# Smaller last routing units, anchor experts two at a time, and the shared expert summed at the end

**Trace summary.** How to read it: one execution, slowest core, us unless ns; L and a number is a source line. 1 busy time by engine, 2 the same in 40 slices (tenths; PEclk the granted TensorE clock), 3 DMA queues, 4 the chain that set the end, 5 groups by cost and what they waited for, 6 DMA issues and landing times.

```text
span 1844.0 us, 30532 instructions
## 1 busy us (share of the span) xinstructions
PE 1524.5 (83%) x11023; PEld 1173.2 (64%) x11023; DVE 922.2 (50%) x2618; ACT 549.3 (30%) x1385; POOL 504.6 (27%) x499
## 2 busy tenths in 40 slices
PE   7668887489999997449997899979850789999987
PEld 4445676389999996226564455555540456899976
DVE  6364666522112112997753356757564312466644
ACT  4203332112122221001111245464541112566630
POOL 1011000021111102423222111062547122566654
PEclk9889999689999998679998799999985955899988
DMA  7766877398989982899998000010114664555566
GB/s 204 206 204 232 317 306 310 149 362 323 333 324 327 334 317 81 190 227 222 222 223 169 13 12 1 12 64 25 63 55 150 236 205 142 148 170 171 170 218 234
DMA packets 174550, 353.67 MB, mean 192 GB/s; under 512 B 12560, under 2 KB 136480, under 8 KB 168128
## 3 DMA queue, kind: packets, MB, share of 16 engines
q1 hardware_dynamic: 153184, 297.72, 52.3%
q0 software_dynamic: 16752, 45.88, 7.1%
q10 hardware_dynamic: 4464, 8.13, 1.5%
HBM read 197.50 MB, written 154.18 MB: 191 GB/s over the span
## 4 chain that ended last, share of the span: by engine, by line
PE 48%; DVE 16%; POOL 7%; issue 4%; DMA 4%; ACT 2%; POOLq 0%; DVEq 0%; ACTq 0%; SPq 0%
PE bank L140 48%; DVE arena L140 16%; POOL arena L140 3%; POOL ys L140 2%; ACT arena L140 2%; POOL xs L140 1%; DMA arena<-in_banka 1%; DMA arena<-ys,arena 1%; DMA xs<-arena 1%; DMA arena<-in_bank 0%; POOL xsa L140 0%; DMA xsa<-arena 0%; DMA arena<-ys 0%; DMA ys<-arena 0%; DMA arena<-xd,arena 0%
## 5 line engine op out<-in xcount | busy, mean ns | idle before, releaser
L140 PE MATMUL bank<-arena 128*128 128x128 f32 (+7 forms) x11023 | 1524.5, 330 | 306.7 <-DVE arena L140 218.0
L140 PEld LDWEIGHTS bank<-arena 128*128 128x128 f32 (+4 forms) x11023 | 1173.2, 177 | 657.6 <-issue 279.2
L140 ACT ACTIVATE arena<-bank 128x512 f32<-128x512 f32 (+4 forms) x671 | 284.5, 456 | 885.5 <-PE bank L140 848.5
L140 POOL TENSOR_TENSOR arena<-arena 128x512 f32<-128x512 f32 (+4 forms) x140 | 149.7, 1069 | 722.1 <-DVE arena L140 603.4
L140 ACT ACTIVATE arena<-bank,arena 128x256 f32<-128x256 f32 (+3 forms) x530 | 221.9, 455 | 267.4 <-PE bank L140 206.4
L140 DVE TENSOR_TENSOR arena<-bank,arena 128x128 f32<-128x128 f32 (+5 forms) x375 | 137.6, 381 | 156.0 <-PE bank L140 87.0
L140 POOL DMA_INDIRECT ys<-arena x158 | 162.1, 1026 | 170.9 <-ACT arena L140 156.9
L140 DVE TENSOR_SCALAR arena<-bank,arena 128x128 f32<-128x128 f32 (+1 forms) x204 | 65.1, 380 | 273.4 <-PE bank L140 273.4
L140 DVE COPY arena<-bank 128x256 f32<-128x256 f32 (+2 forms) x157 | 81.1, 528 | 181.3 <-PE bank L140 181.3
L140 POOL DMA_INDIRECT arena<-xd,arena x47 | 44.5, 947 | 286.7 <-PE bank L140 257.3
L140 DVE TENSOR_SCALAR arena<-arena 128x256 f32<-128x256 f32 (+9 forms) x301 | 95.0, 344 | 44.4 <-POOL arena L140 34.3
(11 more groups left out here) (22 smaller groups left out, 151.9 us busy)
## 6 DMA issues: line engine op xcount, KB each, us to landing
arena<-in_bank SPq DMA_DIRECT2D x47, 2052.0 KB, 8.9
xs<-arena SPq DMA_DIRECT2D x32, 2193.0 KB, 30.4
xsa<-arena SPq DMA_DIRECT2D x16, 2193.0 KB, 10.3
arena<-kd SPq DMA_DIRECT2D x16, 1024.0 KB, 10.8
arena<-xs SPq DMA_DIRECT2D x127, 129.0 KB, 2.2
arena<-ys SPq DMA_DIRECT2D x16, 896.0 KB, 5.8
arena<-in_bank SPq DMA_DIRECT2D x8, 1536.0 KB, 10.1
arena<-in_banka ACTq DMA_DIRECT2D x31, 256.0 KB, 2.7
```

Source lines behind the costliest of these rows:

```text
L140: ins = fn(*a, **kw)
```

**Timings so far.**

| What | Value |
|---|---|
| time, median of 3 | 1852.69 us |
| profiled execution, own time | 1845.84 us |
| its span | 1844.0 us |
| PE busy | 1524.5 us (83%) |
| DVE busy | 922.2 us (50%) |
| ACT busy | 549.3 us (30%) |
| POOL busy | 504.6 us (27%) |
| mean DMA rate | 192 GB/s |
| chain that ended last | PE 48%, DVE 16%, POOL 7% |

**Reference program.**

```python
    x = _layernorm(x + _L1_xattn_ref(ctx_1024, x, ...), axis=-1)
    x = _layernorm(x + _L1_ffn_ref(x, ...), axis=-1)

        # inside _L1_ffn_ref: 2048 tokens, 32 experts of width 128, 16 anchors of width 64
        _, topidx = jax.lax.top_k(masked, TOP_K)                      # 6 experts of two groups
        tw = tw / (tw.sum(-1, keepdims=True) + 1e-20) * ROUTED_SCALE
        routed = jnp.einsum('te,teh->th', cw, eo)                     # silu(x Wg) * (x Wu) @ Wd
        shared = jax.nn.silu(x @ shared_w_gate) * (x @ shared_w_up) @ shared_w_down
        lg = topidx[:, 0] // (E // L)                                 # one anchor per token
        anchor = jnp.einsum('tl,tlh->th', acw, ao)
        out = routed + shared + ANCHOR_ALPHA * anchor
```

**Patch.** The 16 batches are chosen in units of 4, 4, 3, 2, 2, 1 in place of 4, 4, 4, 3, 1, with three sets of buffers. The weight and destination pairs come ready in a table `wd`, so ScalarE copies them, and VectorE has no part in `place`. The last unit's placing comes ahead of the barrier. The first four loads of expert weights start ahead of the barrier, as soon as the attention buffers are free. The first half of the shared expert runs at the end of the attention stage and its product stays in `XT`; its second matmul accumulates in the final sums. Anchor tiles run in pairs: 32 tiles, the two tiles' weights on halves of TensorE's rows or columns, one Silu and one product for both, and weights asked for one step earlier, with eight slots in place of seven.

```diff
-UNITS = ((0, 4), (4, 4), (8, 4), (12, 3), (15, 1))
+UNITS = ((0, 4), (4, 4), (8, 3), (11, 2), (13, 2), (15, 1))
+ROOMS = (0, 0, 0, 1, 0, 2)
-NTA = 31
+NTA = 32
...
-            reuse = 0 < u < len(UNITS) - 1
+            older = [w for w in range(u) if ROOMS[w] == ROOMS[u]][-1:]
...
-                hc = A(a.activation, view(b, 0, [[ROWX, 6], [1, 256]]), view(xg, 256 * c, [[0, 6], [1, 256]]), ACT.Copy, w=[hx, *w])
-                copied[c0 + c] = hc
-                V(v.tensor_copy, view(b, 256, [[ROWX, 6]]), tw6[:, 6 * (c0 + c):6 * (c0 + c) + 6], w=w, free=True)
-                hd = V(v.tensor_scalar, view(b, 257, [[ROWX, 6]]), cc("slot", 4, 6), 896.0 * (c0 + c), None, ALU.add, free=True)
+                A(a.activation, view(b, 0, [[ROWX, 6], [1, 256]]), view(xg, 256 * c, [[0, 6], [1, 256]]), ACT.Copy, w=[hx, *w])
+                hc = A(a.activation, view(b, 256, [[ROWX, 6], [1, 2]]), view(wd, 14 * (c0 + c), [[2, 6], [1, 2]]), ACT.Copy, w=[ht])
...
+        def early():
+            yield
+            S.wait((T.sem, T.n), (V.sem, V.n), (A.sem, A.n), (G.sem, G.n))
+            for i in range(4):
+                load_experts()
+
+        pipeline(items + [nothing() for _ in range(3)] + [early(), post_f(*last)] + [nothing() for _ in range(5)] + [shared(g) for g in range(4)])
+        for _ in placing[-1]:
+            pass
+        barrier()
...
+        def anchors(i):
...
+            two = (2 * i, 2 * i + 1)
...
+            for n in two:
+                wt, ww = aring.get()
+                E = S if n % 4 == 3 else A
+                ws.append((wt, E.dma_at(exps[0:1, n:n + 1], 15, 128, wt[:, 0:ROWA], ins["banka"], wl[n % 8], w=[ra["h"], *ww])))
...
+            for u in range(2):
+                for j in range(2):
+                    for k, (wt, _) in enumerate(ws):
+                        h = mm(bank(bk)[64 * k:64 * k + 64, u * 128:(u + 1) * 128], wt[:, (2 * u + j) * 64:(2 * u + j) * 64 + 64], xt2[:, k * 256 + j * 128:k * 256 + (j + 1) * 128], j == 0, j == 1,
+                               sig=(u == 1 and j == 1))
...
+            hs = [mm(bank(got[k][0])[:, 0:256], hb[64 * k:64 * k + 64, 0:128], wt[64 * k:64 * k + 64, 256:512], True, True, sig=True) for k, (wt, _) in enumerate(ws)]
...
             mm(bank(bk)[:, 0:256], ident, xx, True, False)
+            mm(bank(bk)[:, 0:256], XT[:, c * 128:(c + 1) * 128], wsd, False, False)
```

More of the change, by code:

```diff
@@ L50 @@
 for _n, _w in (("ident", 128), ("tri", 128), ("ones", 128), ("iota", 128), ("iota128", 16), ("tok", 16),
-               ("part", 1), ("mask", 2), ("mhalf", 16), ("less", 16), ("later", 16), ("cos", 64), ("sin", 64), ("slot", 10)):
+               ("part", 1), ("mask", 2), ("mhalf", 16), ("less", 16), ("later", 16), ("cos", 64), ("sin", 64)):
     CST[_n] = (_at, _w)
@@ L1219, in build @@
         limit[0] = 53200
-        top[0], limit[0] = 45776, 53200
+        top[0], limit[0] = 45216, 53200
         XB = Slots([alloc(6 * ROWX) for _ in range(2)])
-        tw6 = alloc(96)
+        wd = alloc(224)
+        h_wd = S.dma(s.dma_start, wd, ins["wd"], Lane(sem()))
         def chooser(nb):
@@ L1243, in build @@
         h_s1, h_sa = [], []
-        top[0], limit[0] = marks[3], 45776
+        top[0], limit[0] = marks[3], 45216
         ctxb = Slots([alloc(1024)])
@@ L1409, in half_f @@
             yield
-        ranked, scored = {}, {}
+        ranked, scored, placed = {}, {}, {}
         def choose_f(u, c0, nb, hx):
-            sc_, sb_, gs8, gs, cmp_, cmp2, gmask, mx1, mi1, id6, OH6h, OHA, big6, twn, ida, at1, ata, pk = last_room if u == len(UNITS) - 1 else room
-            reuse = 0 < u < len(UNITS) - 1
+            sc_, sb_, gs8, gs, cmp_, cmp2, gmask, mx1, mi1, id6, OH6h, OHA, big6, twn, ida, at1, ata, pk = rooms[ROOMS[u]]
+            older = [w for w in range(u) if ROOMS[w] == ROOMS[u]][-1:]
             n4, n6 = 4 * nb, 6 * nb
-            if reuse:
-                A.wait(scored[u - 1])
+            A.wait(*[scored[w] for w in older])
             bk, h = yield from logits(c0, nb, "gw", 32, hx)
@@ L1452, in choose_f @@
             V(v.tensor_copy, view(id6, 0, [[6, nb], [1, 6]]), view(mi1.bitcast(U32), 0, [[8, nb], [1, 6]]))
-            if reuse:
-                V.wait(ranked[u - 1])
+            V.wait(*[ranked[w] for w in older])
             oh4 = view(OH6h, 0, [[192, nb], [32, 6], [1, 32]])
@@ L1469, in choose_f @@
             ranked[u] = h
-            b4, tw = view(big6, 0, [[192, nb], [32, 6], [1, 32]]), tw6[:, 6 * c0:6 * c0 + n6]
+            b4 = view(big6, 0, [[192, nb], [32, 6], [1, 32]])
             V(v.tensor_tensor, b4, oh4, view(sc_, 0, [[32, nb], [0, 6], [1, 32]]), ALU.mult)
-            t3, w1, w2 = view(tw6, 6 * c0, [[6, nb], [1, 6]]), twn[:, 0:nb], twn[:, 16:16 + nb]
-            scored[u] = V(v.tensor_reduce, tw, view(big6, 0, [[32, n6], [1, 32]]), AX.X, ALU.add)
+            t3, w1, w2 = view(wd, 14 * c0, [[14, nb], [2, 6]]), twn[:, 0:nb], twn[:, 16:16 + nb]
+            scored[u] = V(v.tensor_reduce, t3, b4, AX.X, ALU.add, w=[h_wd])
             V(v.tensor_reduce, w1, t3, AX.X, ALU.add)
@@ L1477, in choose_f @@
             V(v.tensor_tensor, t3, t3, view(w2, 0, [[1, nb], [0, 6]]), ALU.mult)
[L1478 removed]
+            placed[u] = V(v.tensor_scalar, t3, t3, 0.2, None, ALU.mult)
             yield
@@ L1492, in choose_f, with place @@
             yield
-            placing.append(place(c0, nb, hx, hp))
+            placing.append(place(c0, nb, hx, hp, placed[u]))
             if u < len(UNITS) - 1:
                 yield from placing[-1]
-        placing, copied = [], {}
-        def place(c0, nb, hx, hp):
+        placing = []
+        def place(c0, nb, hx, hp, ht):
             at = pki.bitcast(I32)[:, 7 * c0:7 * c0 + 7 * nb]
@@ L1505, in place @@
             xg = X[:, 256 * c0:256 * (c0 + nb)]
[L1506 to L1509, removed]
+            A(a.activation, view(b, 0, [[ROWX, nb], [1, 256]]), view(xg, 0, [[256, nb], [1, 256]]), ACT.Copy, w=[hx, *w])
+            hc = A(a.activation, view(b, 256, [[ROWX, nb], [1, 2]]), view(wd, 14 * c0 + 12, [[14, nb], [1, 2]]), ACT.Copy, w=[h_wd])
+            hs = [G.scatter(p.indirect_dma_start, xsa, at[:, 6 * nb + c:6 * nb + c + 1], b[:, ROWX * c:ROWX * c + ROWX], sl[c], w=[hc, hp]) for c in range(nb)]
             h_sa.extend(hs)
@@ L1514, in place @@
                 b, w = XB.get()
-                hc = A(a.activation, view(b, 0, [[ROWX, 6], [1, 256]]), view(xg, 256 * c, [[0, 6], [1, 256]]), ACT.Copy, w=[hx, *w])
-                copied[c0 + c] = hc
-                V(v.tensor_copy, view(b, 256, [[ROWX, 6]]), tw6[:, 6 * (c0 + c):6 * (c0 + c) + 6], w=w, free=True)
-                hd = V(v.tensor_scalar, view(b, 257, [[ROWX, 6]]), cc("slot", 4, 6), 896.0 * (c0 + c), None, ALU.add, free=True)
+                A(a.activation, view(b, 0, [[ROWX, 6], [1, 256]]), view(xg, 256 * c, [[0, 6], [1, 256]]), ACT.Copy, w=[hx, *w])
+                hc = A(a.activation, view(b, 256, [[ROWX, 6], [1, 2]]), view(wd, 14 * (c0 + c), [[2, 6], [1, 2]]), ACT.Copy, w=[ht])
                 hs = []
                 for kk in range(6):
-                    hs.append(G.scatter(p.indirect_dma_start, xs1, at[:, 6 * c + kk:6 * c + kk + 1], b[:, ROWX * kk:ROWX * kk + ROWX], sl[kk], w=[hc, hd, hp]))
+                    hs.append(G.scatter(p.indirect_dma_start, xs1, at[:, 6 * c + kk:6 * c + kk + 1], b[:, ROWX * kk:ROWX * kk + ROWX], sl[kk], w=[hc, hp]))
                     if kk % 2:
@@ L1525, in place, with shared @@
                 XB.put(b, *hs)
+        h_sh = {}
+        def shared(g):
+            bks = []
+            for name in ("sg", "su"):
+                bk, bw = ps.get()
+                T.wait(*bw)
+                for kc in range(2):
+                    h = mm(bank(bk), wcol(name, kc), XT[:, kc * 2048 + g * 512:kc * 2048 + g * 512 + 512], kc == 0, kc == 1, sig=(kc == 1))
+                bks.append(bk)
+            s_ = XT[:, g * 512:g * 512 + 512]
+            h = A(a.activation, s_, bank(bks[0]), ACT.Silu, w=[h])
+            yield
+            h_sh[g] = V(v.tensor_tensor, s_, bank(bks[1]), s_, ALU.mult, w=[h], free=True)
+            ps.put(bks[0], h_sh[g])
+            ps.put(bks[1], h_sh[g])
+            yield
         def post_f(g, b):
@@ L1557, in build @@
                 last = (g, b)
[L1558 to L1565, removed]
+        WB = arena[:, marks[4]:marks[4] + 32 * ROW1]
+        h_wb, r1 = [], {}
         def load_experts():
@@ L1569, in load_experts @@
             h_wb.append(S.dma(s.dma_start, view(WB, 4 * i * ROW1, [[ROW1, 4], [1, ROW1]]), ins["bank1"][512 * i:512 * (i + 1), :].rearrange("(e p) n -> p e n", p=128), Lane(sem()), w=[r1["h"]] if i >= 4 else ()))
-        for i in range(4):
-            load_experts()
+        def early():
+            yield
+            S.wait((T.sem, T.n), (V.sem, V.n), (A.sem, A.n), (G.sem, G.n))
[5 more added lines that the diff above has]
+        barrier()
+        limit[0] = 45216
+        top[0] = marks[4] + 32 * ROW1
```

(126 more changed lines are left out.)

6 lines of the change are left out of this document (3 added, 3 removed).

**Forecast.** It took GpSimd's scatters as the limit ending the attention stage, then in the anchor tiles shared DMA and later TensorE at clock 0.50. Terms 8 + 41 - 7 - 8 = 34 us gave 1818 us, range 1794 to 1840.

**Effect.** The kernel now needs 3.2% less time.

The changed kernel takes 1785.34 us (median of 10 runs, 1778.34 to 1794.35); the kernel before, run beside it, 1848.27 us (10 runs, 1830.6 to 1858.32). The ratio is 0.9681, 95% interval [0.9642, 0.972]: 63 us faster on the medians, outside the range on record on its fast side. The profiled executions differ by 56.9 us of span.

A forecast was written before the change was run, and what follows sets the result against it.

The forecast's parts named there:

- The anchor tiles: First to last anchor gather: early loads, departed shared matmuls and overlapping pairs cut 110.7 us to 70, 41 us less.
- The clock in the expert tiles: Expert tiles: starting sooner, they meet more of the about 42 us at the lower clock level, a guessed 8 us loss.
- The final sums: Final sums, where TensorE is full: 16 added matmuls at 0.43 us each cost 7 us in all.
- The end of the attention stage: Before the first anchor gather: smaller units start GpSimd's scatters earlier, with fewer ahead of the last batch, gaining 8 us.
- The strongest rival: Anchor pairs starve on weights, clock stays 0.50 for 160 us of expert tiles: about 1875 us; chance of slower 0.08.

**Why the prediction was right in direction and short by half.**

**The cause.** The kernel became 63 us faster (1848.27 to 1785.34 us), and some 42 us of that come from the anchor tiles in pairs: with the pairs alone undone it took 1827.6 us. From the first anchor gather to the end of the last anchor matmul it was 140.0 us before, 122.4 us with the pairs alone undone, and 78.4 us after. The main cause is TensorE's clock. One tile at a time, with matmuls that use 64 columns or 64 rows beside the transposes, TensorE was busy for 119.0 of the 122.4 us at a grant of 0.50, the lower of its two levels (1.2 of 2.4 GHz). With the same tiles, still one at a time and with the same count of matmuls, but each using all rows and columns, the mean grant was 0.91, the anchor tiles took 73.8 us, and the kernel 1783.6 us: all of the pairs' gain without a pair. The pairs had a mean grant of 0.74; DMA was busy for 0.89 of their time, and the transfers are now their main limit. The rest of the 63 us comes mostly from what was moved out of the way: with the pairs kept, and the old units, the late expert loads and the shared matmuls beside the anchor tiles put back together, the kernel took 1802.3 us, 17 us more.

The pairs also overlap. Busy time by mean grant, an estimate of what TensorE needs at its upper level, is 59.5 us one at a time (119.00 by 0.50), 58 us with the whole array (63.90 by 0.91), and 38.5 us in pairs (51.97 by 0.74). With the pairs kept and most of the overlap taken out (53 us by this estimate, at a mean grant of 0.77) the tiles took 83.8 us and the kernel 1796.6 us: 31 of the 42 us come without it, and the last 11 with it or with the order of steps that it brings. That is its worth once the clock has risen. What it would have brought at a grant of 0.50 no run shows; 38.5 us at half speed would be 77 us of TensorE and its waits, so it may have been another way to much of the same gain.

These are the windows with those numbers: pairs undone, whole array, after, and pairs without most of the overlap (length, busy us of TensorE, its weight loads, VectorE, ScalarE and GpSimd, then granted clock, DMA share, GB/s).

```profile
1441.50:1563.90 122.40, 119.00 (x391) 76.58 (x392) 33.65 (x152) 16.26 (x48) 30.75 (x33) 0.50 0.60 197
```

```profile
1442.20:1516.00 73.80, 63.90 (x392) 49.56 (x393) 33.91 (x152) 16.26 (x48) 30.96 (x33) 0.91 0.94 327
```

```profile
1439.90:1518.30 78.40, 51.97 (x391) 34.77 (x392) 28.98 (x120) 11.31 (x31) 28.97 (x31) 0.74 0.89 303
```

```profile
1433.90:1517.70 83.80, 69.15 (x391) 48.08 (x392) 27.86 (x120) 11.55 (x32) 29.38 (x31) 0.77 0.84 281
```

**The anchor tiles, 41 us forecast.** This is the step that failed most. It was: from 110.7 us between first and last gather to 70, as early loads and shared matmuls leave, pairs halve the passes if they overlap, and 23 MB at 330 GB/s remain. Between those gathers it measured 64.9 us, and about 22 MB moved up to the first expert gather, so the transfers were priced well. But the last gather is not the end of the tiles. Before, TensorE had 29.3 us of anchor matmuls left behind it, full and at a grant of 0.50, and 13.5 us after; to the last anchor matmul the gain is 61.6 us, 20.6 more than forecast. This is the window of before from the last anchor gather to the last anchor matmul:

```profile
1548.20:1577.50 29.30, 29.30 (x96) 18.93 (x96) 5.14 (x27) 6.43 (x17) 7.74 (x9) 0.50 0.42 131
```

Its reason was half right. It put the gain on overlap and on transfers and took the grant of 0.50 for given. Overlap is real (0.090 against 0.123 us busy for a record of a 64-column matmul), and the early loads, put back, cost 8.8 us here and 12.3 us of the kernel's time; but the grant rose, and that was enough for all that the pairs brought.

**The clock in the expert tiles, 8 us of loss forecast.** The second failed step, from the same mistake. It took the 42 us at the lower level behind 1540 for the expert tiles' own and reasoned that expert tiles which start sooner meet more of it. But 37.5 of those 42 us were the anchor tiles': the first expert gather is issued at 1552.0, but anchor matmuls fill TensorE until 1577.5, and the grant is 1.00 from 1582 on. The expert tiles, from the last anchor matmul to the last expert matmul, took 200.8 us before and 203.1 after, a loss of 2.3 us in place of 8. The 0.50 was not a delay that runs from the start of a stage; it came with the anchor matmuls. The Trainium skill says in "TensorE: Matmul & The Clock Gate", section "What's actually happening", that the gate follows how busy the engine has been, and that activity releases the throttle. The trace of the tiles one at a time does not agree as far as busy time goes: 97% busy for 122.4 us, and no release. Which property of those matmuls held the level, rows, columns or their sequence, these runs do not settle.

**The final sums, 7 us of loss forecast.** The third failed step. It priced 16 more matmuls because TensorE reads as full there (20.00 of 20 us). The matmuls came, and the time from the last expert matmul to the end stayed at 65.7 us. A full engine was not the one that sets the pace. The timeline of VectorE shows the sum of one batch starting every 3.05 us, before:

```profile
1816.50 0.42 DVE L140 TENSOR_TENSOR arena<-bank,arena 128x256 f32<-128x256 f32 x1 [0.68 <-POOL arena L140]
...
1819.56 0.42 DVE L140 TENSOR_TENSOR arena<-bank,arena 128x256 f32<-128x256 f32 x1 [0.69 <-POOL arena L140]
...
1822.61 0.42 DVE L140 TENSOR_TENSOR arena<-bank,arena 128x256 f32<-128x256 f32 x1 [0.68 <-POOL arena L140]
```

and after:

```profile
1762.55 0.42 DVE L141 TENSOR_TENSOR arena<-bank,arena 128x256 f32<-128x256 f32 x1 [0.69 <-POOL arena L141]
...
1765.60 0.42 DVE L141 TENSOR_TENSOR arena<-bank,arena 128x256 f32<-128x256 f32 x1 [0.68 <-POOL arena L141]
...
1768.66 0.42 DVE L141 TENSOR_TENSOR arena<-bank,arena 128x256 f32<-128x256 f32 x1 [0.69 <-POOL arena L141]
```

In brackets stands what ended its wait: GpSimd. Each batch goes from VectorE to GpSimd and back for its layer norm, and this loop takes 3.05 us. TensorE needs six matmuls of 0.43 us, 2.6 us, for a batch before and seven, 3.0 us, after; the extra matmul fits into what the loop leaves. TensorE ran ahead of the loop and was full because there was work queued; it was done 12.8 us ahead of the end before (1786.53 + 44.66 of 1844.0) and 6.7 us after (1729.61 + 50.75 of 1787.1).

**The end of the attention stage, 8 us forecast.** From the first anchor scatter to the first gather it measured 4.0 us less (236.5 to 232.5). Six kernels with the new units, after among them, have 230.4 to 236.4 us there, one profile each, so a gain of this size is not clear of what one profile differs from another. With the old units, the late loads and the shared matmuls beside the anchor tiles put back it was 242.2 us, so the smaller units, with the shared expert's new place, are worth some 6 to 12 us against that kernel. Placing the last unit ahead of the barrier, which that kernel and the changed one have and the kernel before has not, may give part of it back; no run shows it alone. The wait for a scatter to land has not left the chain, where 2.57 us of it stand in place of 5.88: it has moved from VectorE to ScalarE, as the timeline of ScalarE in after shows at the last batch's copy (in brackets the whole wait before it):

```profile
1432.64 1.59 ACT L141 ACTIVATE arena<-arena 128x1536 f32<-128x1536 f32 x2 [7.31 <-DMA xs<-arena]
```

**The sum.** The forecast was 8 + 41 - 7 - 8 = 34 us. Measured, in the same order, it was 4.0 + 61.6 - 0.0 - 2.3 = 63.3 us in the two profiles, less 6.4 us that they differ by ahead of the first anchor scatter.

**The strongest rival, pairs that starve at the lower clock,** did not come. Pairs do starve, TensorE being busy for 51.97 of 78.4 us, yet the grant rose to a mean of 0.74, and from 1540 the expert tiles ran at 1.00.

**What to carry to other kernels.**

Where TensorE is full at a granted clock of 0.50, ask why before counting passes: try the same matmuls on the whole array, with padding that costs no time, before rebuilding the loop; here that, with the rest of the change kept, gave what pairing gave (1783.6 and 1785.3 us). An engine that reads as full in a pipelined stage may only be running ahead, so measure the period of what consumes its results (3.05 us here) before pricing work that is added to it. And let a stage end where its last matmul ends, not where the next stage's first transfer is issued: here gathers ran ahead by 25.5 us before and 8.9 after, and who cuts there finds a gain in expert tiles that belongs to the anchor tiles.

**What the runs showed of the hardware that was not expected.**

A TensorE that is busy nearly all of the time can stay at its lower clock level. In the kernel with the pairs alone undone it was granted 0.50 from 1442 to 1570, busy for 119.0 of 122.4 us with anchor tiles one at a time, matmuls of 64 columns or 64 rows and transposes between them. The last of these matmuls ended at 1563.9, and in the 10 us from 1570, when expert tiles with the whole array had taken over, the mean grant was 0.97:

```profile
1570.00:1580.00 10.00, 10.00 (x77) 9.50 (x76) 5.80 (x24) 6.67 (x19) 5.64 (x6) 0.97 0.46 142
```

The opposite holds as well: with pairs TensorE was idle for a third of the time and had a mean grant of 0.74. Matmuls on different column halves do overlap in float32, 0.090 instead of 0.123 us busy for a record when neighbours in the queue mostly share their columns. The Trainium skill gives up to two times where a matmul's small dimension is at most 64, in "TensorEngine Tiling (Array Packing)", section "Theoretical Speedup"; the trace shows a factor of 1.4 in these two kernels, at mean grants that were not the same (0.82 and 0.87).
